# The last unit of a fused attention and feed-forward kernel: its second LayerNorm and its store reordered and split

## The edit

It concerns the last unit alone. ScalarE sums, squares, scales and stores out `rb` by a chain of its own, ahead of the work on `ra`; the few scalars in between are worked out on VectorE in `last_rb`, which stands between `c21_out` and `c11_out`. `ra` is summed and squared by halves, the squares of both halves about the mean of the first half, and `last_ra` corrects the variance for that. Ln and Exp then run on one column, ScalarE scales the first half of `ra` and VectorE the second half. The first half is stored by GpSimd's queue, the second by SyncE's. The sync program waits for its store at its end.

```diff
@@ -636,6 +636,10 @@
             e.wait_ge(t_u, 7 * (u - 1) + 6)
             e.wait_ge(v_hs, 4 * (u - 1) + 4)
             e.dma_start(out=fA12[:], in_=h_src(u, 1)).then_inc(d_a12, 16)
+        ta, tb = tiles(NU - 1)
+        e.wait_ge(v_ln2, 4 * (NU - 1) + 13)
+        e.dma_start(out=out[ta // NT, ta % NT, :, 512:1024], in_=ra[1][:, 512:1024]).then_inc(d_b1o2, 16)
+        e.wait_ge(d_b1o2, 64)
 
     def tensor_program(e):
         def product(w, i, wt, bank, adds, first=None):
@@ -1259,8 +1263,38 @@
             e.activation(s1u[b][:], PB[4 * b][:, :], AF.Identity).then_inc(s_us1, 1)
             if u:
                 ln2_rest(u - 1)
-        ln2_sums(NU - 1)
-        ln2_rest(NU - 1)
+
+        s, v, c = 8 * (NU - 1), 4 * (NU - 1), 9 * (NU - 1)
+        e.wait_ge(v_u, c + 7)
+        e.activation(junk2[:], rb[1][:], AF.Identity, accum_out=lnt2[:, 1:2]).then_inc(s_ln2, 1)
+        e.wait_ge(v_ln2, v + 2)
+        e.activation(junk2[:], rb[1][:], AF.Square, scale=LN2_SQ, bias=lnt2[:, 5:6],
+                     accum_out=lnt2[:, 7:8]).then_inc(s_ln2, 1)
+        e.wait_ge(v_ln2, v + 3)
+        e.activation(lnt2[:, 9:10], lnt2[:, 7:8], AF.Ln).then_inc(s_ln2, 1)
+        e.wait_ge(s_ln2, s + 3)
+        e.activation(lnt2[:, 11:12], lnt2[:, 9:10], AF.Exp, scale=-0.5).then_inc(s_ln2, 1)
+        e.wait_ge(v_ln2, v + 4)
+        e.activation(rb[1][:], rb[1][:], AF.Identity, bias=lnt2[:, 13:14], scale=lnt2[:, 11:12]).then_inc(s_ln2, 1)
+        e.wait_ge(v_u, c + 8)
+        e.activation(junk2[:, 0:512], ra[1][:, 0:512], AF.Identity, accum_out=lnt2[:, 0:1]).then_inc(s_ln2, 1)
+        e.wait_ge(v_ln2, v + 6)
+        e.activation(junk2[:, 0:512], ra[1][:, 0:512], AF.Square, scale=LN2_SQ, bias=lnt2[:, 4:5],
+                     accum_out=lnt2[:, 6:7]).then_inc(s_ln2, 1)
+        e.wait_ge(v_u, c + 9)
+        e.activation(junk2[:, 512:1024], ra[1][:, 512:1024], AF.Identity, accum_out=lnt2[:, 1:2]).then_inc(s_ln2, 1)
+        e.wait_ge(s_ln2, s + 8)
+        e.activation(junk2[:, 512:1024], ra[1][:, 512:1024], AF.Square, scale=LN2_SQ, bias=lnt2[:, 4:5],
+                     accum_out=lnt2[:, 7:8]).then_inc(s_ln2, 1)
+        e.wait_ge(s_ln2, s + 9)
+        e.wait_ge(v_ln2, v + 11)
+        e.activation(lnt2[:, 9:10], lnt2[:, 7:8], AF.Ln, scale=1.0 / (D * LN2_SQ * LN2_SQ),
+                     bias=lnt2[:, 14:15]).then_inc(s_ln2, 1)
+        e.wait_ge(s_ln2, s + 10)
+        e.activation(lnt2[:, 11:12], lnt2[:, 9:10], AF.Exp, scale=-0.5).then_inc(s_ln2, 1)
+        e.wait_ge(v_ln2, v + 12)
+        e.activation(ra[1][:, 0:512], ra[1][:, 0:512], AF.Identity, bias=lnt2[:, 13:14],
+                     scale=lnt2[:, 11:12]).then_inc(s_ln2, 1)
 
     def vector_program(e):
         def heads(a):
@@ -1834,6 +1868,44 @@
         def ln2_shift(u):
             e.wait_ge(s_ln2, 8 * u + 6)
             e.tensor_tensor(lnt2[:, 12:14], lnt2[:, 2:4], lnt2[:, 10:12], op=OP.mult).then_inc(v_ln2, 1)
+
+        def last_rb():
+
+            s = 8 * (NU - 1)
+            e.wait_ge(s_ln2, s + 1)
+            e.tensor_scalar(lnt2[:, 3:4], lnt2[:, 1:2], -1.0 / D, None, op0=OP.mult).then_inc(v_ln2, 1)
+            e.tensor_scalar(lnt2[:, 5:6], lnt2[:, 1:2], -LN2_SQ / D, None, op0=OP.mult).then_inc(v_ln2, 1)
+            e.wait_ge(s_ln2, s + 2)
+            e.tensor_scalar(lnt2[:, 7:8], lnt2[:, 7:8], 1.0 / (D * LN2_SQ * LN2_SQ), EPS_LN,
+                            op0=OP.mult, op1=OP.add).then_inc(v_ln2, 1)
+            e.wait_ge(s_ln2, s + 4)
+            e.tensor_tensor(lnt2[:, 13:14], lnt2[:, 3:4], lnt2[:, 11:12], op=OP.mult).then_inc(v_ln2, 1)
+
+        def last_ra():
+
+            s, v = 8 * (NU - 1), 4 * (NU - 1)
+            e.wait_ge(s_ln2, s + 6)
+            e.tensor_scalar(lnt2[:, 2:3], lnt2[:, 0:1], -1.0 / D, None, op0=OP.mult).then_inc(v_ln2, 1)
+            e.tensor_scalar(lnt2[:, 4:5], lnt2[:, 0:1], -LN2_SQ / 512, None, op0=OP.mult).then_inc(v_ln2, 1)
+            e.wait_ge(s_ln2, s + 7)
+            e.tensor_scalar(lnt2[:, 14:15], lnt2[:, 6:7], 1.0 / (D * LN2_SQ * LN2_SQ), EPS_LN,
+                            op0=OP.mult, op1=OP.add).then_inc(v_ln2, 1)
+            c12_out(NU - 1)
+            e.wait_ge(s_ln2, s + 8)
+            e.scalar_tensor_tensor(lnt2[:, 15:16], lnt2[:, 1:2], 1.0 / D, lnt2[:, 2:3],
+                                   op0=OP.mult, op1=OP.add).then_inc(v_ln2, 1)
+            e.scalar_tensor_tensor(lnt2[:, 3:4], lnt2[:, 1:2], -1.0 / D, lnt2[:, 2:3],
+                                   op0=OP.mult, op1=OP.add).then_inc(v_ln2, 1)
+            e.wait_ge(v_ln2, v + 8)
+            e.scalar_tensor_tensor(lnt2[:, 15:16], lnt2[:, 15:16], -1.0, lnt2[:, 15:16],
+                                   op0=OP.mult, op1=OP.mult).then_inc(v_ln2, 1)
+            e.wait_ge(v_ln2, v + 10)
+            e.tensor_tensor(lnt2[:, 14:15], lnt2[:, 14:15], lnt2[:, 15:16], op=OP.add).then_inc(v_ln2, 1)
+            e.wait_ge(s_ln2, s + 11)
+            e.tensor_tensor(lnt2[:, 13:14], lnt2[:, 3:4], lnt2[:, 11:12], op=OP.mult).then_inc(v_ln2, 1)
+            e.wait_ge(v_ln2, v + 12)
+            e.tensor_scalar(ra[1][:, 512:1024], ra[1][:, 512:1024], lnt2[:, 11:12], lnt2[:, 13:14],
+                            op0=OP.mult, op1=OP.add).then_inc(v_ln2, 1)
 
         def c12_out(u):
             b = u % 2
@@ -2112,11 +2184,10 @@
             if nxt:
                 h_s1_lo(u + 1)
                 h_a22(u + 1)
+            else:
+                last_rb()
             c11_out(u)
-        c12_out(NU - 1)
-        ln2_mean(NU - 1)
-        ln2_var(NU - 1)
-        ln2_shift(NU - 1)
+        last_ra()
 
     def gpsimd_program(e):
         def zero_blocks(si):
@@ -2239,10 +2310,12 @@
         for u in range(NU):
             ta, tb = tiles(u)
             b = u % 2
-            e.wait_ge(s_ln2, 8 * u + 7)
+            last = u == NU - 1
+            e.wait_ge(s_ln2, 8 * u + (5 if last else 7))
             e.dma_start(out=out[tb // NT, tb % NT, :, :], in_=rb[b][:]).then_inc(d_ob[b], 16)
-            e.wait_ge(s_ln2, 8 * u + 8)
-            e.dma_start(out=out[ta // NT, ta % NT, :, :], in_=ra[b][:]).then_inc(d_oa[b], 16)
+            e.wait_ge(s_ln2, 8 * u + (12 if last else 8))
+            cols = slice(0, 512 if last else D)
+            e.dma_start(out=out[ta // NT, ta % NT, :, cols], in_=ra[b][:, cols]).then_inc(d_oa[b], 16)
             if u + 2 < NU:
                 add_b2(u + 2)
         for b in range(2):
```

## The computation

```python
# x: 16 x 2048 x 1024 float32
q_kern, k_kern = exp(q - max(q)), exp(k - max(k))
kv    = einsum('bhsd,bhse->bhde', k_kern, v)
y     = einsum('bhqd,bhde->bhqe', q_kern, kv) / (einsum('bhqd,bhd->bhq', q_kern, k_sum) + 1e-6)
x     = layernorm(x + y @ Wo.T + bo)
h     = relu(x @ quantize(W1).T + b1)
x     = layernorm(x + h @ quantize(W2).T + b2)     # (x - mean) / sqrt(var + 1e-5)
```

## The kernel as it stood

| | before |
|---|---|
| time, median of 3 | 3035.52 us (3033.78 to 3198.93) |
| profiled execution: time | 3029.67 us |
| profiled execution: span of the slowest core (core 3) | 3028.0 us |
| spans of the 8 cores | 3015.5 to 3028.0 us |
| granted TensorE clock, mean | 0.987 to 0.989 |
| busy share PE / DVE / ACT / POOL | 96% / 70% / 30% / 17% |
| PE on the chain that ended last | 91% |

### One profiled run, no edit

How to read it: one execution, slowest core, us unless ns; L and a number is a source line. 1 busy time by engine, 2 the same in 40 slices (tenths; PEclk the granted TensorE clock), 3 DMA queues, 4 the chain that set the end, 5 groups by cost and what they waited for, 6 DMA issues and landing times.

```text
span 3028.0 us, 48746 instructions; the slowest of 8 cores (3015.5 to 3028.0 us)
## 1 busy us (share of the span) xinstructions
PE 2920.9 (96%) x17460; PEld 1729.1 (57%) x17460; DVE 2127.7 (70%) x2684; ACT 897.0 (30%) x1517; POOL 504.4 (17%) x465
## 2 busy tenths in 40 slices
PE   5999999998999989999999999999999999999997
PEld 1455545553455544454788888888864444444443
DVE  8876688888777767775566666666558767676772
ACT  4444301001333333335434443334311111111111
POOL 0110023331011111112111111111121212121220
PEclk8999999999999999999999999999999999999999
DMA  5676723346233342324644344443553333333331
GB/s 151 200 215 215 207 81 108 101 127 201 77 107 116 101 125 84 105 77 136 206 159 152 117 153 158 163 134 132 195 174 126 125 139 142 115 147 124 127 125 42
DMA packets 174524, 415.80 MB, mean 137 GB/s; under 512 B 12352, under 2 KB 94288, under 8 KB 164304
## 3 DMA queue, kind: packets, MB, share of 16 engines
q1 hardware_dynamic: 135184, 269.01, 28.1%
q0 software_dynamic: 39104, 143.68, 13.4%
HBM read 268.98 MB, written 143.66 MB: 136 GB/s over the span
## 4 chain that ended last, share of the span: by engine, by line
PE 91%; DVE 3%; DMA 3%; issue 2%; ACT 1%; SPq 0%; DVEq 0%; ACTq 0%; POOL 0%; POOLq 0%
PE p L852 13%; PE p L854 13%; PE p L897 12%; PE p L898 12%; PE p L647 9%; PE p L650 9%; PE p L649 9%; PE p L792 2%; PE p L793 2%; PE p L717 2%; PE p L796 2%; PE p L795 2%; PE p L797 2%; PE p L794 2%; PE p L778 1%
## 5 line engine op out<-in xcount | busy, mean ns | idle before, releaser
L852 PE MATMUL p<-boph,w1s 128*128 128x256 bf16 x3584 | 784.4, 273 | 6.3 <-ACT s1p L1131 6.3
L854 PE MATMUL p<-bopl,w1s 128*128 128x256 f16 x3584 | 784.3, 273 | 0.0
L852 PEld LDWEIGHTS p<-boph,w1s 128*128 128x128 fp8e4 x3584 | 351.1, 98 | 48.3 <-issue 7.1
L854 PEld LDWEIGHTS p<-bopl,w1s 128*128 128x128 fp8e4 x3584 | 351.0, 98 | 41.0
L897 PE MATMUL p<-w2b,fS 128*128 128x512 fp8e4 x768 | 291.1, 379 | 0.8 <-DVE rb L1872 0.8
L898 PE MATMUL p<-w2b,lS 128*128 128x512 fp8e4 x768 | 291.1, 379 | 0.0
L897 PE MATMUL p<-w2b,fA 128*128 128x512 fp8e4 x512 | 194.0, 379 | 0.0
L898 PE MATMUL p<-w2b,lA 128*128 128x512 fp8e4 x512 | 194.0, 379 | 0.0
L1766 DVE TENSOR_TENSOR lA<-fA 128x2048 f16<-128x2048 f32 x48 | 139.7, 2911 | 60.2 <-DMA fA<-hd 60.2
L1766 DVE TENSOR_TENSOR lS<-fS 128x2048 f16<-128x2048 f32 x64 | 169.4, 2648 | 4.8
L650 PE MATMUL p<-wkT_,xlo 128*128 128x512 bf16 x448 | 172.4, 385 | 0.0
(11 more groups left out here) (271 smaller groups left out, 5885.6 us busy)
## 6 DMA issues: line engine op xcount, KB each, us to landing
hd<-st POOLq DMA_DIRECT2D x128, 512.0 KB, 5.6
fA<-hd SPq DMA_DIRECT2D x64, 1024.0 KB, 6.8
xa<-xfm SPq DMA_DIRECT2D x32, 512.0 KB, 5.6
xb<-xfm SPq DMA_DIRECT2D x32, 512.0 KB, 7.3
gsl<-w1r SPq DMA_DIRECT2D x32, 512.0 KB, 5.9
gsl<-w2r SPq DMA_DIRECT2D x32, 512.0 KB, 5.5
wsl<-w1r SPq DMA_DIRECT2D x32, 512.0 KB, 3.5
xt<-xtm SPq DMA_DIRECT2D x32, 512.0 KB, 3.5
```

The costliest lines, as they stand in the source:

```text
L852: e.matmul(bank[:, 0:256], w1s[:, j, i, c, :], boph[g % 2][:, i, c, :], start=(not adds and c == 0), stop=False, skip_group_check=adds)
L854: last = e.matmul(bank[:, 0:256], w1s[:, j, i, c, :], bopl[g % 2][:, i, c, :], start=False, stop=(c == 3), skip_group_check=adds)
```

## On the chip

The edit hardly moved the run time (-0.19%).

The kernel became faster by a small, measurable amount: the ratio to the kernel before is 0.9981, with a 95% interval of 0.9973 to 0.9989, which on 3035.4 us is 5.8 us (3.3 to 8.2). The medians, 3029.7 us after and 3035.4 before, leave out the executions, some of either kernel, that fell in a disturbed state, in which the cores of a die show a lower clock and take longer.

A forecast was written before the change was run, and what follows sets the result against it. TensorE was taken to bound the kernel until the last matmul at 3008.7 us, then a serial norm and store chain. Savings of 4.5 us (norm) and 0.3 (store) make 4.8; forecast 3030.7 us, 3024 to 3037 in 8 of 10 cases.

The forecast's parts named there:

- the last matmul's time would not move: Everything up to the last matmul, ending at 3008.7 us and set by TensorE: claimed untouched by the change.
- the second tile would fit under the last two products: Last unit's second tile, complete 12.9 us before the last matmul's end: about 5.5 us of ScalarE plus store claimed to fit.
- 3.4 us would be left behind the last sum: Norm chain behind VectorE's last sum into the tile: claimed to shrink from 7.9 to about 3.4 us, gaining 4.5.
- Half a scaling: End of the norm chain: ScalarE's half of the scaling claimed at about 0.7 us, VectorE's half beside it.
- Ln and Exp were put at 0.65: Norm chain behind the last sum, after the half-width square: Ln and Exp claimed to take 0.65 us.
- Five small VectorE operations: Norm chain behind the last sum: five claimed to run beside the half-width square of 0.9 us.
- the last store would save 0.3 us: Last store, 3.3 us: 0.3 saved by estimate, with two queues and no other tile's store ahead.
- The sum: Whole gain at the kernel's end: 4.8 us, 0.16% of the time.
- The range forecast: Whole kernel's time: 3030.7 us predicted, 3024 to 3037 in 8 of 10 cases.
- The main risk named: Whole time: scatter ahead of the last matmul exceeds the gain, the split store's two waits cost some; ends at 3038 us.

## Afterwards

### Why the prediction was right, and where its terms were off

**The main cause.** The kernel became faster because the serial work behind the last matmul shrank: from the end of the last matmul to the end it takes 14.15 us in place of 19.30 on the median core, 5.15 us less, against a measured gain of 5.8 us (3.3 to 8.2). Norming and storing the second tile under the last two products accounts for 2.90 us of this: with that part alone the tail was 16.40 us. With the other parts added in this order, summing and squaring the first tile by halves, the first half under the last product, is worth another 1.29 (tail 15.11), scaling on two engines 0.37 (14.74) and two queues for the store 0.59 (14.15).

**That the last matmul's time would not move: borne out as far as it can be seen.** TensorE was busy 18.30 of the last 18.30 us before its end, with a granted clock of 1.00, although ScalarE now worked 5.57 us in that stretch. Its end, as the mean over the 8 cores of the profiled execution, was 3002.9 us before and 3002.0 to 3002.9 in the four kernels that hold parts of the change, among them one that has all but the second queue for the store (3002.5). In the profile of the whole change it was 3006.4. That execution belongs to the series in which the kernel before took longer too, by 4.6 us (3035.4 us against 3030.8 in the other series), so this is not put down to the change; why the series differ is open.

**That the second tile would fit under the last two products: right.** Its ScalarE chain was forecast at about 5.5 us and took 5.25 (2999.56 to 3004.81); its store landed 3.9 us before the last matmul ended. Its square and its scaling, about 1.25 us each, left the chain behind VectorE's last sum, as forecast: with this part alone it fell from 7.90 to 5.35 us.

**That 3.4 us would be left behind the last sum: 3.62 measured.** The forecast's terms add up to 3.45, and two of them were small. Half a scaling was put at 0.7 us and takes 0.81; Ln and Exp were put at 0.65 and take 0.73, as Ln, which now takes its bias from memory, takes 0.29 in place of 0.20. Halving a pass does not halve its time: 1.06 became 0.63, 1.15 became 0.72, 1.24 became 0.81, so each halving saves 0.43 us. Five small VectorE operations were forecast to run hidden beside the square; they were four, and were hidden.

The Trainium skill, "ScalarE: Activation LUTs", section "What ACT_TABLE_LOAD costs", gives a fixed part, a time for each element, and about 93 ns for each operand of one value a partition. The trace agrees: the same half width takes 0.63, 0.72 and 0.81 us with none, one and two such operands, and Ln gains 0.09 us by one.

**That the last store would save 0.3 us: the term that was mis-sized.** It measured 0.9 us, 3.3 to 2.4 us to landing. The forecast had one estimate for two reasons, the other tile's store out of the way and two queues for the same bytes. The first alone gave 0.4 (3.3 to 2.9 us, with the second tile early and the first stored whole by one queue), and the split another 0.5. Likely this is because the half that lands last carries 256 KB and the other half had begun 0.7 us sooner: with the halves begun only 0.45 us apart, in the kernel without the first tile's norm, the last took 2.6 us. The size and the head start were not tested apart.

The Trainium skill, "DMA: Bandwidth & Descriptors", section "Anatomy of one DMA — SWDGE (gpsimd) path", describes a DMA of GpSimd's path as about 2.0 us fixed and a part that grows with the bytes. The trace agrees roughly: 2.4 us for 256 KB, with SyncE's half beside it, and 2.9 for 512 KB leave an estimated 1.9 us for none, by a straight line through the two.

**The sum.** Forecast 4.8 us (4.5 + 0.3), measured 5.15 in the tail (4.28 in the norm, 0.9 in the store), and 3029.7 us for the 3030.7 forecast. That the sum comes out so near is in part luck: the chain gave 0.2 us less than forecast and the store 0.6 more. The range forecast, 3024 to 3037 us, holds the time before, 3035.4, as well, so that the time fell within it says little of the mechanism; the tail does. The main risk named was that scatter would hide the gain and the wait for two stores eat a part of it, with the time at 3038 us. The scatter was there, 5 us after and 8 before, but all 11 executions after that count were faster than all 17 before; and SyncE's half landed 1.1 us before GpSimd's and held up nothing.

**What stays open.** Whether the change moved anything ahead of the last matmul by under 2 us can't be told from these runs; the interval of the ratio is too wide. That the tail counts one for one is shown to about 1 us: with the first tile's norm left out altogether the tail was 8.63 us shorter than before, and the mean span of the 8 cores 8.7 us (7.5 to 9.8).

### What to carry to other kernels

Work behind the last matmul counts in full, however idle its engines are over the span: look at the last 20 us by themselves, and move whatever is already complete, here a whole tile's norm and store, under the products that still run. Measure so small a gain by the stretch that it acts on, on all cores, and not by one execution's total: here the totals of two profiled executions differed by 1.5 us where the stretch had shrunk by 4.9 to 5.2 on every core. Cut a pass into halves only if one half can run earlier or on another engine, since a halved pass still costs more than half.

### What the runs showed of the hardware

The way from release to landing differs between the two queues. With both halves released at the same moment (no norm of the first tile), SyncE began its store 0.11 us after VectorE's sum ended (3008.74 to 3008.85) and GpSimd 0.56 us after it (3009.30). The same 256 KB then took 2.1 us to land from SyncE and 2.6 from GpSimd, so SyncE's half was there 0.95 us sooner. GpSimd's 0.54 to 0.56 us from release to start is the same on all cores of all six profiled kernels but one: it is 0.62 in the kernel in which GpSimd waits for two engines. Storing the last tile, or the later half of it, by SyncE was not tried.

The Trainium skill, "DMA: Bandwidth & Descriptors", section "Specifications", puts the first byte at about 0.6 us on SyncE's path and about 1 us on GpSimd's. The trace agrees in direction, with 0.5 us between the times to landing, 2.1 and 2.6; but a landing is not a first byte, and the two stores ran at the same time, so no run here shows how much of the 0.5 is the path's. The 0.45 us between the starts comes on top of that.
